# Two attention layers with experts: the second parity of k moved by DMA instead of by transposes, outputs of two units per bank, all tasks placed anew

## The edit

The `kO` turns, their copies and the second addition in `rotate` go. `k1` gets the parity as an outer dimension; `kT` fills parity 0, and two DMAs per half of the tokens (`swap_halves`) write the other parity from the other half of the partitions. The one for the second half of the tokens stands on the queue behind `We1` and one expert of `We2`. `q_tok` and `k_tok` hold one half of the tokens only. Two units share bank O, and one copy empties both. The probabilities' turns are bound to a bank and an engine by group (`TURNED`), in any of the eight banks, each with a semaphore of its own. There are 8 `prob` and 6 `probT` buffers instead of 6 and 4. Banks, engines and the order of all tasks on all engines are new. `ident` and `mask` are passed as inputs but not loaded.

```diff
-NP_, NPT = 6, 4
+NP_, NPT = 8, 6
 ROUTE_MASK = 10
 WARM_START = 10
-EARLY_PAIRS = 6
-
-
-W0_ORDER = [[("q", n, 256), ("k", n, 256)] for n in range(4)] + [[("v", n, 512)] for n in range(2)]
+EARLY_PAIRS = 4
+EARLY_WE2 = 1
...
+TURNED = {
+    0: ("T0", "A"), 2: ("O", "A"), 4: ("T0", "A"), 6: ("O", "A"), 8: ("T1", "A"), 9: ("M", "D"), 10: ("T1", "A"),
+    11: ("M", "A"), 12: ("S0", "A"), 13: ("T1", "A"), 14: ("T0", "A"), 15: ("S2", "A"), 16: ("T0", "A"), 17: ("S0", "A"),
+    18: ("S1", "A"), 19: ("O", "A"), 20: ("T1", "A"), 21: ("M", "A"), 22: ("S1", "A"), 23: ("T1", "A"), 24: ("T0", "A"),
+    25: ("T1", "A"), 26: ("T0", "A"), 27: ("S2", "A"), 28: ("S0", "A"), 29: ("S0", "A"), 30: ("S3", "A"), 31: ("T1", "A"),
+}
...
-        q_tok = sb("q_tok", [P, NT, H, DK])
-        wf_above, wf_sign, wf_full = [q_tok[:, 0, 2 * n:2 * n + 2, :].rearrange("p b d -> p (b d)") for n in range(3)]
-
-        k_tok = sb("k_tok", [P, NT, NJ, 3, DK])
+        q_tok, k_tok = [sb(n, [P, H, DK]) for n in ("q_tok", "k_tok")]
+        wf_above, wf_sign, wf_full = [q_tok[:, 2 * n:2 * n + 2, :].rearrange("p b d -> p (b d)") for n in range(3)]
         v_tok = [w_raw[:, :, :].rearrange("p n f -> p (n f)")[:, t * HD:(t + 1) * HD] for t in range(NT)]
 
 
         q1 = sb("q1", [P, NT, HPT, NJ, TPH])
-        k1 = sb("k1", [P, NT, HPT, 2, NJ, TPH])
+        k1 = sb("k1", [P, NT, 2, HPT, NJ, TPH])
...
-        def output_of(u):
-
-            if u < N0:
-                t, i = tile_of(u), u % (N0 // NT)
-                return oT[:, 2 * i:2 * i + 2, t * P:(t + 1) * P], ps_o[:, 0:T].rearrange("p (a q) -> p a q", a=2)
-            h = 2 * (u - N0)
-            return (oT[:, :, h * TPH:(h + 2) * TPH].rearrange("p j (a t) -> p a j t", a=2),
-                    ps_o[:, 0:T].rearrange("p (a j t) -> p a j t", a=2, j=NJ))
+        def output_of(n):
+
+            if n < N0 // 2:
+                t, j = n // 2, n % 2 * 4
+                return oT[:, j:j + 4, t * P:(t + 1) * P], ps_o[:, :].rearrange("p (a q) -> p a q", a=4)
+            h = 4 * (n - N0 // 2)
+            return (oT[:, :, h * TPH:(h + 4) * TPH].rearrange("p j (a t) -> p a j t", a=4),
+                    ps_o[:, :].rearrange("p (a j t) -> p a j t", a=4, j=NJ))
+
+        def turned(k):
+
+            return list(TURNED).index(k) + 1
...
+            def swap_halves(t):
+
+                sp.wait_ge(emptied["kT", t], 1)
+                sp.wait_ge(emptied["kT", t + 2], 1)
+                for s in range(2):
+                    half, other = slice(s * DK, (s + 1) * DK), slice((1 - s) * DK, (2 - s) * DK)
+                    sp.dma_start(k1[half, t, 1, :, :, :], k1[other, t, 0, :, :, :]).then_inc(k_swapped[t], 16)
+
+            def load_we2(experts):
+                for e in experts:
+                    sp.dma_start(we2[:, e, :, :], t_in["We2"][e].rearrange("(f p) d -> p f d", p=P)).then_inc(we2_loaded, 16)
+
+            swap_halves(0)
             move_v(0)
 
             sp.wait_ge(s_ready, 2 * N0)
             sp.wait_ge(pv_done, N0)
             sp.dma_start(we1[:, :, :], t_in["We1"].rearrange("e d f -> d e f")).then_inc(we1_loaded, 16)
+            load_we2(range(EARLY_WE2))
+            swap_halves(1)
             move_v(1)
-            for e in range(E):
-                sp.dma_start(we2[:, e, :, :], t_in["We2"][e].rearrange("(f p) d -> p f d", p=P)).then_inc(we2_loaded, 16)
+            load_we2(range(EARLY_WE2, E))
...
                 o, t, f = banks[bank_of(name, m)], m % 2, m // 2
-                pe.wait_ge(rotated, rotations(name[0], m) + (name == "kO"))
+                pe.wait_ge(rotated, ROTATED.index((name[0], m)) + 1)
                 for j in range(4 * f, 4 * f + 4):
-                    pair = {"qT": q_tok[:, t, 2 * j:2 * j + 2, :], "kT": k_tok[:, t, j, 1:3, :], "kO": k_tok[:, t, j, 0:2, :]}[name]
+                    pair = (q_tok if name == "qT" else k_tok)[:, 2 * j:2 * j + 2, :]
                     last = pe.transpose(o[:, (j - 4 * f) * P:(j - 4 * f + 1) * P], pair.rearrange("p b d -> p (b d)"), ident[:, :])
...
-                        after("kO", tile_of(u) + 2 * f)
+                    pe.wait_ge(k_swapped[tile_of(u)], 32)
...
-                            last = pe.matmul(o[:, a * T:(a + 1) * T], q1[rows, t, n, :, :].rearrange("p j t -> p (j t)"),
-                                             k1[rows, t, n, :, :, :].rearrange("p e j t -> p (e j t)"), start=True, stop=True)
+                            last = pe.matmul(o[:, a * T:(a + 1) * T].rearrange("p (e c) -> p e c", e=2),
+                                             q1[rows, t, n, :, :].rearrange("p j t -> p (j t)"),
+                                             k1[rows, t, :, n, :, :].rearrange("p e j t -> p e (j t)"), start=True, stop=True)
...
-            def turn_probs(u):
-                if u:
-                    after_copies(u - 1)
-                for s in range(2):
-                    pe.wait_ge(norm_ready, 2 * u + s + 1)
-                    src = prob[:, (2 * u + s) % NP_, :]
-                    blocks = 2 * keys_of(u) // P
-                    o = ps_t[0][:, s * T:(s + 1) * T] if blocks == 2 else ps_t[s]
-                    for n in range(blocks):
-                        last = pe.transpose(o[:, n * P:(n + 1) * P], src[:, n * P:(n + 1) * P], ident[:, :])
-                    last.then_inc(t_ready, 1)
+            def turn_probs(k):
+
+                o, blocks = banks[TURNED[k][0]], 2 * keys_of(k // 2) // P
+                for n in (k, k + 1) if blocks == 2 else (k,):
+                    pe.wait_ge(norm_ready, n + 1)
+                    for b in range(blocks):
+                        at = (n - k) * T + b * P
+                        last = pe.transpose(o[:, at:at + P], prob[:, n % NP_, b * P:(b + 1) * P], ident[:, :])
+                last.then_inc(t_ready, 1)
 
             def outputs(u):
-                after_copies(u)
-                if u:
-                    after_outputs(u - 1)
+
+                o = ps_o[:, u % 2 * T:(u % 2 + 1) * T]
+                after_copy(2 * u)
+                if keys_of(u) > P:
+                    after_copy(2 * u + 1)
+                if u >= 2 and u % 2 == 0:
+                    after_outputs(u // 2 - 1)
...
+            turn("kT", 0)
             after("k", 2)
-            project("q", 2)
+            turn("kT", 2)
+            after_copy(11)
+            project("v", 0)
+            after("kT", 0)
+            turn_probs(12)
+            after("q", 0)
+            turn_probs(13)
+            after("V", 3)
+            turn_probs(14)
+            after("v", 0)
+            out_first(1)
+            after("kT", 2)
+            turn_probs(15)
+            outputs(6)
             outputs(7)
-            after_exps(13)
-            out_first(1)
+            after("v", 2)
+            turn("qT", 2)
+            after_copy(15)
+            turn("qT", 0)
             out_last(1)
-            after_outputs(7)
-            turn("kT", 0)
-            after("q", 0)
-            turn("kO", 0)
-            after("v", 0)
-            turn("kT", 2)
-            after("q", 2)
-            turn("qT", 0)
-            after_copies(7)
-            turn("kO", 2)
-            after("kT", 2)
-            transpose_x(2)
-            after("out", 1)
-            turn("qT", 2)
-            after("xT", 2)
-            project("k", 1)
-            after("kO", 2)
-            project("k", 3)
-            after("v", 2)
-            project("v", 1)
-            after("kO", 0)
+            after_copy(12)
             after("qT", 2)
             scores(8)
             after("qT", 0)
+            after("q", 2)
+            scores(9)
+            after("out", 1)
+            transpose_x(2)
+            scores(10)
+            after_exps(18)
+            project("k", 1)
+            after_outputs(3)
+            logits()
+            after_copy(13)
+            project("k", 3)
+            after_copy(14)
+            turn_probs(16)
+            after_exps(20)
+            turn_probs(17)
+            after("k", 1)
+            scores(11)
+            after("xT", 2)
+            project("v", 3)
+            after("k", 3)
+            project("q", 1)
+            after_copy(16)
+            turn("kT", 1)
+            after_exps(22)
+            turn("kT", 3)
+            after_exps(21)
+            turn_probs(18)
+            after("logit", 0)
+            turn_probs(19)
+            after("q", 1)
+            turn_probs(20)
+            after_copy(17)
+            project("q", 3)
+            after("kT", 3)
+            project("v", 1)
+            after_copy(19)
+            outputs(8)
+            after("v", 3)
+            turn_probs(21)
+            after("q", 3)
+            turn("qT", 1)
+            after_copy(18)
+            turn_probs(22)
+            after_copy(20)
+            turn_probs(23)
+            after_exps(23)
+            turn("qT", 3)
+            outputs(9)
+            after_copy(23)
+            place()
+            after("qT", 1)
+            after_copy(22)
```

(412 more changed lines are left out.)

130 lines of the change are left out of this document (46 added, 84 removed), and 23 rows, old and new, of the table TASKS.

## What the kernel has to compute

```python
x = L0_attn_x                                   # per core: 256 tokens x 128, float32
xn = layernorm(x)
x = x + causal_attention(xn) + xn @ (ternary(weight) * alpha).T + bias      # 16 heads of 64, scale 8
xn = layernorm(x)
# second layer: q, k, v = xn @ w.T, *reshaped* (not transposed) to 16 heads of 256 rows x 64:
q = rope((xn @ wq.T).reshape(H, N, 64)); k = rope((xn @ wk.T).reshape(H, N, 64)); v = (xn @ wv.T).reshape(H, N, 64)
attn = softmax(q @ k.T / 8) @ v                 # no mask; reshaped back to (N, 1024), then @ wo.T
moe  = top-1 of 8 experts, 32 slots each: gelu(xe @ W1[e]) @ W2[e], scattered back times the gate
out  = x + attn @ wo.T + moe
```

## The kernel as it stood

| | |
|---|---|
| time, median of 3 runs (lowest, highest) | 98.89 us (98.75, 99.08) |
| the profiled execution | 98.89 us, span of its slowest core 97.0 us |
| spans of the cores | 95.1 to 97.0 us |
| busy of the span: TensorE, VectorE, ScalarE, GpSimd | 91.3, 65.5, 62.4, 57.1 us |
| granted clock of TensorE, every stretch | 1.00 |
| ScalarE busy in 50-60, 60-70, 70-80, 80-90 us | 7.20, 8.61, 7.20, 4.80 us |
| VectorE busy in 50-60, 60-70, 70-80, 80-90 us | 8.25, 8.85, 8.53, 4.31 us |

### One profiled run, no edit

How to read it: one execution, slowest core, us unless ns; L and a number is a source line. 1 busy time by engine, 2 the same in 40 slices (tenths; PEclk the granted TensorE clock), 3 DMA queues, 4 the chain that set the end, 5 groups by cost and what they waited for, 6 DMA issues and landing times.

```text
span 97.0 us, 2402 instructions; the slowest of 8 cores (95.1 to 97.0 us)
## 1 busy us (share of the span) xinstructions
PE 91.3 (94%) x820; PEld 75.9 (78%) x820; DVE 65.5 (67%) x226; ACT 62.4 (64%) x197; POOL 57.1 (59%) x67
## 2 busy tenths in 40 slices
PE   5979999999999998999989999997999999999990
PEld 5949888876777996788967888876887887489990
DVE  0363667889879943668627988898799795074531
ACT  5064599999999797062294499999693869900000
POOL 5200099789999667999611999980880795300000
DMA  1696897999000000005155899325789700000001
GB/s 56 126 294 183 242 311 222 177 250 279 18 0 0 7 0 0 3 0 215 59 124 134 189 326 358 122 66 140 228 191 244 212 14 0 0 7 0 0 0 54
DMA packets 13675, 11.76 MB, mean 121 GB/s; under 512 B 1120, under 2 KB 10464, under 8 KB 13664
## 3 DMA queue, kind: packets, MB, share of 16 engines
q1 hardware_dynamic: 13664, 11.62, 43.9%
HBM read 10.44 MB, written 1.18 MB: 120 GB/s over the span
## 4 chain that ended last, share of the span: by engine, by line
PE 86%; DVE 7%; issue 2%; ACT 1%; POOL 1%; DVEq 0%
PE ps_T L502 11%; PE ps_S L281 9%; PE ps_O L529 7%; PE ps_S L483 7%; PE ps_S L488 7%; PE ps_M L281 6%; PE ps_O L519 6%; PE ps_T L281 5%; PE ps_O L291 5%; PE ps_O L281 2%; PE ps_S L538 2%; DVE nmax L846 2%; PE ps_S L446 2%; PE ps_O L538 2%; PE ps_M L378 1%
## 5 line engine op out<-in xcount | busy, mean ns | idle before, releaser
L1215 POOL TENSOR_TENSOR prob<-prob,rinv 128x512 f32<-128x512 f32 (+1 forms) x32 | 29.4, 936 | 9.7 <-DVE rinv L851 9.5
L1081 ACT ACTIVATE prob<-ps_S,nmax 128x256 f32<-128x256 f32 (+1 forms) x64 | 28.3, 473 | 3.5 <-DVE nmax L846 3.5
L1206 POOL TENSOR_TENSOR w_split<-w_raw,w_split 128x512 fp32r<-128x512 f32 (+1 forms) x11 | 11.6, 1079 | 7.6 <-ACT w_split L1050 7.6
L502 PE MATMUL ps_T<-ident,prob 128*128 128x128 f32 x112 | 15.4, 277 | 0.1
L1089 ACT ACTIVATE probT<-ps_T 128x512 f32<-128x512 f32 x18 | 10.9, 618 | 6.1 <-PE ps_T L502 6.1
L1081 ACT ACTIVATION_READ_ACCUMULATOR prob<-ps_S,nmax 128x1 f32 x64 | 14.8, 232 | 0.0
L502 PEld LDWEIGHTS ps_T<-ident,prob 128*128 128x128 f32 x112 | 12.3, 140 | 2.3 <-issue 1.4
L844 DVE CUSTOM_DVE_ANT_0 ps_S<-ps_S,mask 128x128 f32<-128x128 f32 (+1 forms) x32 | 10.6, 384 | 1.8 <-PE ps_S L483 1.5
L846 DVE TENSOR_REDUCE nmax<-ps_S 128x2 f32<-128x512 f32 x16 | 10.5, 678 | 0.3 <-PE ps_S L488 0.3
L529 PE MATMUL ps_O<-probT,v 128*64 128x128 f32 x128 | 8.8, 279 | 0.1
L488 PE MATMUL ps_S<-k,q 64*128 64x256 f32 x64 | 8.0, 389 | 0.7 <-DVE q L804 0.7
(11 more groups left out here) (176 smaller groups left out, 169.1 us busy)
## 6 DMA issues: line engine op xcount, KB each, us to landing
w_raw<-in_w_dram SPq DMA_DIRECT2D x11, 256.0 KB, 5.8
we<-in_We_dram SPq DMA_DIRECT2D x1, 2048.0 KB, 11.2
we<-in_We_dram SPq DMA_DIRECT2D x8, 256.0 KB, 5.4
v_scratch<-w_raw SPq DMA_DIRECT2D x4, 256.0 KB, 3.3
v<-v_scratch SPq DMA_DIRECT2D x16, 64.0 KB, 2.6
w_out<-in_lin_dram SPq DMA_DIRECT2D x1, 512.0 KB, 7.8
w_out<-in_wo_dram SPq DMA_DIRECT2D x1, 512.0 KB, 8.1
w_raw<-in_w_dram SPq DMA_DIRECT2D x2, 128.0 KB, 3.9
```

The costliest lines, as they stand in the source:

```text
L502: last = pe.transpose(o[:, n * P:(n + 1) * P], src[:, n * P:(n + 1) * P], ident[:, :])
L1081: ins = act.activation(p[:, a * keys:(a + 1) * keys], o[:, a * keys:(a + 1) * keys], ACT.Exp, bias=nm[:, a:a + 1], scale=-1.0 if u < N0 el ...
L1206: ins = pool.tensor_tensor(w_split[layer][:, 1, piece, cols], w_raw[:, piece, cols], w_split[layer][:, 0, piece, cols].bitcast(F32), ALU.s ...
L1215: pool.tensor_tensor(pv, pv, rinv[:, k % NP_, :].unsqueeze(2).broadcast_to([P, 2, keys]), ALU.mult).then_inc(norm_ready, 1)
```

## Measured

Faster: a run takes 1.0% less time than it did.

| | before | after |
|---|---|---|
| time | 98.89 us (median of 3) | 97.90 and 97.97 us (two of six executions) |
| ratio after / before | | 0.9896, 95% interval 0.9849 to 0.9942 |
| spans of the cores at full clock, median | 95.7 us (144 spans of the reruns beside the experiments) | 94.7 us (39 spans) |

What follows compares the result with a forecast made beforehand. The prediction took TensorE as the bound, busy 91.3 of the 97.0 us span. Sum: 98.9 - 1.8 (kO turns) - 0.2 (idle pieces) + 0.3 (new waits) = 97.2 us, range 95.7 to 99.0 us.

Steps and rivals of the forecast that it cites:

- the 1.8 us of the turns: Second layer, TensorE nearly gapless: removing four kO turns, 16 transposes at 0.44 us per four, surely saves 1.8 us.
- 0.2 us of the idle pieces: TensorE, 42 to 73 us: a 0.2 us gain, a share of two idles behind VectorE, 0.36 and 0.69 us.
- 0.3 us of new waits: Second layer: 0.3 us charged because about eight more turned copies of 618 ns go to ScalarE.
- the first DMA copies of k are hidden: Before scores(8): the first swap has some 5 us of other work between its source and the scores, so costs nothing.
- the second land near 67 us: Second swap queues behind We1, issued near 51 us, and lands near 67 us, before scores(12) is due near 70 us.
- The way to the other side that was named the strongest: Laden ScalarE or the swap behind We1 makes TensorE wait 2.5 us more: 99.7 us; chance of slower overall 0.16.

## Review

### Why the prediction was right, and where its terms were off

**The main cause.** The kernel gained 1.0 us (97.9 against 98.9) because 16 transposes of 1.76 us, the second turning of k, left TensorE in an order in which TensorE is the bound. Both halves of that are needed. With the same transposes taken out of the old order and nothing put in their place, the time was 0.9977 of before (0.9932 to 1.0021), about 0.2 us and not clear of noise. With 16 transposes put back into the new order, the median span of the cores at full clock rose from 94.7 to 96.85 us, above the 95.7 of before. With the second turning and the DMA copies of k both left out, that median was 94.4 us in the new order and 95.4 in the old one. So the new order is worth 1.0 us when the transposes are gone and nothing while they are there, at least with the extra ones placed at the first turning of k. Which part of the new order lets the gain through (sequence, banks, engines of the copies, 8 and 6 buffers instead of 6 and 4) was not separated, but for the paired outputs below.

**The step that the second layer has almost no gaps, so that the 1.8 us of the turns are surely gained.** This step came near the right sum but was not sound, and that the sum held is in part luck. In the old order two of the four turns stood before a transpose that waits for VectorE's normalized x: without them that transpose came at the same distance (2.39 us behind the first kT turn, as before), and TensorE idled 0.9 us instead. A timeline without gaps shows that TensorE was busy, not that it would have been released earlier. That only the rebuilt order cashes the transposes was nowhere in the forecast, which gave the order 0.2 us.

**The step that 0.2 us of the idle pieces are gained and 0.3 us of new waits are charged.** These terms were mis-sized: net they made a loss of 0.1 us, and the measured one is 1.76 - 1.0 = about 0.8 us. By the trace most of it is one stretch at 50 us of core 3, where scores of three units come one after another. TensorE first waits 0.83 us for the normalized x of the second tile, then eight matmuls take 1.87 us instead of 0.97 while the exponentials free their banks. That is some 1.8 us of waits, where all idle pieces of the old order between 42 and 73 us were 0.36 and 0.69 us, together 1.05. The DMA copies of k account for about 0.3 us (the new kernel without them: spans 94.4 us against 94.7, which is near what the spans can tell). The stretch at 50 us was read from the trace; no run took it away.

**The step that the first DMA copies of k are hidden and the second land near 67 us, before the scores of unit 12.** Right, for a reason that holds in part. On core 3 they were issued at 41.93 and 62.57 us and landed within 4.0 us, the last near 67 us; the scores of units 8 and 12 began at 48.70 and 68.64 us. But it was not `We1` (the experts' first weights, 2 MB) that set the time of the second: `We1` was issued at 50.92 and had landed after 10.8 us, and the copies went out as soon as ScalarE had emptied the last turned k. On core 0, where the loads in front took up to 13.7 us, they did stand behind them, and TensorE waited 0.6 us. That depends on the order. With the copies put into the old order, `We1` went out at 56.60 us, the second copies of k landed up to 10.7 us after their issue, TensorE waited 6.24 us on core 3, and the kernel took 108.61 us. The Trainium skill, page "DMA: Bandwidth & Descriptors", section "Queues, rings and completion order", says that each DMA engine takes descriptors in ring order; the trace agrees: the copies that needed 10.7 us stood 3.3 us behind `We1`, and on core 3 of the new kernel, with `We1` landed, they needed 3.1 to 4.0 us. With these copies moved ahead of `We1` in the old order the wait fell to 0.58 us, and the v behind `We1` became late instead (102.50 us).

**The way to the other side that was named the strongest: ScalarE or the second copy of k makes TensorE wait 2.5 us more.** Of its two halves ScalarE did not bind as feared: it was busy 66.7 instead of 62.4 us, but from 60 to 70 us, where it was fullest before, 7.37 instead of 8.61 of 10 us, and it is in none of the longer waits of the second layer by name, except through the exponentials at 50 us. The other half was a real danger, under-priced: in the old order it came to 6.2 us, because `We1` was started late there.

**The paired outputs** were given no price in the forecast, and they have none that the runs can tell: alone in the old order, with one copy for two units, they gave 1.0046 of the time before (0.9997 to 1.0095).

### What to carry to other kernels

Before counting a removed instruction of the busiest engine as gained, ask for each place what releases the next instruction behind it; if another engine does so at about the same time, the gain waits for a new order. A small transfer that a matmul needs is priced by what is in front of it on the queue when it is issued, here 3.5 us or 10.7 us for the same copy. Every wait of the issuing engine moves all transfers behind it: `We1` went out 6.2 us later when the engine that issues it first waited for k.

### What the runs showed of the hardware

A wait of TensorE can be paid twice. With the DMA copies of k in the old order, TensorE stood still for 6.2 to 7.7 us, by core. On core 3 the granted clock, 1.00 until then, was 0.91 in the 5 us of the wait and 0.50 in the 5 us behind them (1.2 GHz, the lower of its two levels, against 2.4), and the 16 matmuls of the scores of unit 12 took 3.79 us instead of 2.00. All eight cores had mean clocks of 0.950 to 0.968 in all four executions of that kernel. The Trainium skill, page "TensorE: Matmul & The Clock Gate", section "HAM oscillation — how this bites in real kernels", describes a wait for DMA that throttles the engine so that the next tile starts cold; the trace agrees, 3.79 against 2.00 us.

The new kernel's clock is the less steady one. On core 5 of its profiled execution (span 97.8 us, mean clock 0.965) the clock fell in the stretch at 50 us, where TensorE had waited 0.84 us for the normalized x and then for the exponentials (the window, its length, the busy us of TensorE, its weight loads, VectorE, ScalarE and GpSimd, the granted clock, the busy share of the DMA engines, GB/s):

```profile
50.00:55.00 5.00, 4.55 (x19) 3.40 (x20) 4.70 (x15) 4.34 (x19) 3.76 (x4) 0.79 0.79 167
55.00:60.00 5.00, 5.00 (x20) 3.51 (x20) 1.56 (x6) 2.11 (x6) 3.75 (x4) 0.52 0.98 317
```

Eight matmuls of scores behind it took 2.02 us against 1.13 on core 3. The other seven cores had the same wait for x and kept a mean clock of 0.998 or more, so the wait alone does not decide it, and no run filled that stretch. Of 48 core spans of the new kernel 9 had a mean clock below 0.998, of 152 core spans of the kernel before only 8. The sum of the prediction had no term for this.

A copy of 256 KB between the two halves of the partitions landed in 3.1 to 4.0 us on core 3 of the new kernel, much like the store of v to DRAM (3.2 us), and in up to 5.6 us on core 0, where loads were still under way in front of it.
